# Setup vectors loaded as rows, weight splits and exp(k) times count on VectorE, a centred output projection, and weight gathers behind the first routed rows

### Which function is being tuned?

```python
# mixing layer
x1 = jnp.pad(x, ((0, 0), (1, 0), (0, 0)))[:, :-1, :]          # x here is layernorm(x)
r = jnp.einsum('btd,od->bto', x * r_mu + x1 * (1.0 - r_mu), Wr)  # k and v alike
wkv = _wkv(w, u, k, v)          # scans over time: A (decay), Bacc (growth)
#   out = A + jnp.exp(u + kt) * (vt * Bacc + ct)      ct: a count, max(t - 1, 0)
return jnp.einsum('btd,od->bto', jax.nn.sigmoid(r) * wkv, Wo)
# expert layer: 8 experts, 2 per token, F = 512, and a shared one
logits = flat @ gate_W.T
top_v, top_i = jax.lax.top_k(softmax(logits), 2)
g = silu(jnp.einsum('td,edf->etf', flat, w1_e)); u = jnp.einsum('td,edf->etf', flat, w3_e)
out_e = jnp.einsum('etf,efd->etd', g * u, w2_e)
routed = jnp.einsum('te,etd->td', gates, out_e)
return 0.5 * shared + 0.5 * routed
# whole
x = x + layernorm(mixing(layernorm(x)));  x = x + layernorm(experts(layernorm(x)))
```

### What does the change do?

Six small vectors and the gate weights are loaded as rows of one tile from ScalarE's queue and turned by one transpose, where five of the vectors were loaded as columns, one element per partition. The x loads come ahead of the weight loads; the weights come, and are split, in steps 2 to 6 rather than 1 to 4, and the image is written from steps 6 and 7 on. DVE in place of POOL does the 18 subtractions of the split, at the end of its steps, and the product of exp(k) and the count. The output projection's weight is centred over its output dimension, so the layer norm behind it needs no mean and no bias. The first weight gather is issued, and the other three only once the first slot's rows have landed.

```diff
             half = E // 2
-            return {1: range(0, E), 2: range(E, E + half), 3: range(E + half, 2 * E), 4: range(2 * E, SPLITS)}.get(t, ())
+            return range((t - 2) * half, min((t - 1) * half, SPLITS)) if 2 <= t <= 6 else ()
...
         def _(sp):
+            sp.dma_start(xcols(0), x_t[0]).then_inc(x_in[0], 16)
             for n, wd in enumerate((Wr_d, Wk_d, Wv_d, Wo_d)):
                 sp.dma_start(raw[:, n, :], wd).then_inc(w_small, 16)
-            sp.dma_start(xcols(0), x_t[0]).then_inc(x_in[0], 16)
-            sp.dma_start(gate_raw[:, :], gate_d).then_inc(w_small, 16)
-            for n, vd in enumerate((rmu_d, kmu_d, vmu_d)):
-                sp.dma_start(mu[:, n:n + 1], vd.rearrange("(d a) -> d a", a=1)).then_inc(w_small, 16)
-            sp.dma_start(wvec[:, :], w_d.rearrange("(d a) -> d a", a=1)).then_inc(w_small, 16)
-            sp.dma_start(uvec[:, :], u_d.rearrange("(d a) -> d a", a=1)).then_inc(w_small, 16)
...
-            for load, n in ((load_x, 1), (load_w13, 0), (load_w13, 1), (load_x, 2), (load_x, 3),
-                            (load_w13, 2), (load_x, 4), (load_w13, 3), (load_w13, 4)):
+            for load, n in ((load_x, 1), (load_x, 2), (load_x, 3), (load_w13, 0), (load_w13, 1), (load_x, 4)):
                 load(n)
...
+                if isinstance(t, int) and t in (3, 4, 5):
+                    load_w13(t - 1)
...
+                if isinstance(t, int) and t == 6:
+                    image_w2()
+                if isinstance(t, int) and t == 7:
+                    image_w13()
...
                 if within(b, NB):
-                    rsqrt(Own(pool, own["pool2"], 1, b, pool_passed), ln2_stats, b + 1,
-                          veps2[:, :], nmean2[:, :], rstd2[:, :], nbias2[:, :], ln2_rstd, J)
-                if within(m, NB):
-                    pool.wait_ge(exps_ready, m + 1)
+                    pool.wait_ge(ln2_stats, b + 1)
                     pool.sem_inc(pool_passed, 1)
-                    wait(pool, y_ready, m - 1)
-                    pool.sem_inc(pool_passed, 1)
-                    g.tensor_tensor(ekcnt[:, par, :], ek[:, par, :], cnt[:, :], ALU.mult).then_inc(ekcnt_ready, 1)
+                    g.tensor_tensor(rstd2[:, :], veps2[:, :], mhalf[:, 0:J], ALU.pow).then_inc(ln2_rstd, 1)
...
-                for n in splits(t):
-                    hi, lo, raw_w = weight(n)
-                    pool.wait_ge(hi_ready, n + 1)
-                    pool.sem_inc(pool_passed, 1)
-                    g.tensor_tensor(lo, raw_w, hi.bitcast(F32), ALU.subtract).then_inc(lo_ready, 1)
...
-            for at in range(WB):
+            fetch(0)
+            pool.wait_ge(xs_in[0], 16)
+            pool.sem_inc(pool_passed, 1)
+            for at in range(1, WB):
                 fetch(at)
...
+            act.dma_start(vrow[0:E, :], gate_d).then_inc(w_small, 16)
+            for n, vd in enumerate((rmu_d, kmu_d, vmu_d, w_d, u_d)):
+                act.dma_start(vrow[E + n:E + n + 1, :], vd.rearrange("(a d) -> a d", a=1)).then_inc(w_small, 16)
...
-                    norm(lambda j: an[:, j, :], ps_attn[:, :].rearrange("p (j d) -> p j d", d=D), rstd2, nbias2)\
-                        .then_inc(an_ready, 1)
+                    for j in range(J):
+                        last = s.activation(an[:, j, :], ps_attn[:, j * D:(j + 1) * D], ACT.Copy, scale=rstd2[:, j:j + 1])
+                    last.then_inc(an_ready, 1)
...
-            v.tensor_scalar(woT[:, :], bank[0][:, 3 * P:4 * P], 0.5, None, ALU.mult).then_inc(setup_dve, 1)
-            v.tensor_copy(gateT[:, :], bank[1][:, 0:E]).then_inc(setup_dve, 1)
+            v.tensor_reduce(wo_sum[:, :], bank[0][:, 3 * P:4 * P], AX_X, ALU.add).then_inc(setup_dve, 1)
+            dve.wait_ge(setup_dve, 11)
+            v.tensor_scalar(wo_mean[:, :], wo_sum[:, :], 1.0 / D, None, ALU.mult).then_inc(setup_dve, 1)
+            dve.wait_ge(setup_dve, 12)
+            v.tensor_scalar(woT[:, :], bank[0][:, 3 * P:4 * P], wo_mean[:, 0:1], 0.5, ALU.subtract, ALU.mult)\
+             .then_inc(setup_dve, 1)
...
+                def m_ekcnt():
+                    mix.did(v.tensor_tensor(ekcnt[:, bp, :], ek[:, bp, :], cnt[:, :], ALU.mult))
...
-                    v.tensor_scalar(veps2[:, :], mv2[:, :, 1], EPS, None, ALU.add)
-                    v.tensor_scalar(nmean2[:, :], mv2[:, :, 0], -1.0, None, ALU.mult).then_inc(ln2_stats, 1)
+                    v.tensor_scalar(veps2[:, :], mv2[:, :, 1], EPS, None, ALU.add).then_inc(ln2_stats, 1)
...
-                        (has_b, m_vb, m_aprev), (has_r, residual), (has_b, m_cnt), (has_r, (third_stats, 0)),
+                        (has_b, m_vb, m_aprev, m_ekcnt), (has_r, residual), (has_b, m_cnt), (has_r, (third_stats, 0)),
...
+                for n in splits(t):
+                    hi, lo, raw_w = weight(n)
+                    dve.wait_ge(hi_ready, n + 1)
+                    v.tensor_tensor(lo, raw_w, hi.bitcast(F32), ALU.subtract).then_inc(lo_ready, 1)
```

More of the change, by code:

```diff
@@ L128, in build @@
     XW = D + 2
+    VECS = E + 5
     NOWHERE = float(4 * TOK)
@@ L163, in build @@
         raw = sb("raw", [P, 4, P])
-        gate_raw = sb("gate_raw", [E, P])
+        vrow = sb("vrow", [VECS, P])
         mix_w = sb("mix_w", [P, 3, 2, P])
         woT = sb("woT", [P, P])
-        gateT = sb("gateT", [P, E])
-        mu = sb("mu", [P, 3])
+        wo_sum, wo_mean = sb("wo_sum", [P, 1]), sb("wo_mean", [P, 1])
+        vcol = sb("vcol", [P, VECS])
+        gateT, mu, wvec, uvec = vcol[:, 0:E], vcol[:, E:E + 3], vcol[:, E + 3:E + 4], vcol[:, E + 4:E + 5]
         omu = sb("omu", [P, 3])
-        wvec = sb("wvec", [P, 1])
-        uvec = sb("uvec", [P, 1])
         eu = sb("eu", [P, 1])
@@ L288, in build @@
         rk_psum, v_psum, exps_ready = sem("rk_psum"), sem("v_psum"), sem("exps_ready")
-        ekcnt_ready, y_ready, attn_psum, an_ready = sem("ekcnt_ready"), sem("y_ready"), sem("attn_psum"), sem("an_ready")
+        y_ready, attn_psum, an_ready = sem("y_ready"), sem("attn_psum"), sem("an_ready")
         xf_ready, xfT_psum, xfT_ready = sem("xf_ready"), sem("xfT_psum"), sem("xfT_ready")
@@ L304, in build @@
         fstats, frstd, fn_ready, res_ready = sem("fstats"), sem("frstd"), sem("fn_ready"), sem("res_ready")
-        own = {k: sem("own_" + k) for k in ("stats1", "ln3", "mix", "ln2", "route", "place", "table", "pool1", "pool3", "pool2",
+        own = {k: sem("own_" + k) for k in ("stats1", "ln3", "mix", "ln2", "route", "place", "table", "pool1", "pool3",
                                             "acc", "poolf")}
@@ L377, in load_w13, with image_w2, image_w13 @@
                       .then_inc(w13_in[n], 16)
-            for load, n in ((load_x, 1), (load_w13, 0), (load_w13, 1), (load_x, 2), (load_x, 3),
-                            (load_w13, 2), (load_x, 4), (load_w13, 3), (load_w13, 4)):
+            for load, n in ((load_x, 1), (load_x, 2), (load_x, 3), (load_w13, 0), (load_w13, 1), (load_x, 4)):
                 load(n)
[L383 to L392, removed]
+            def image_w2():
+                sp.dma_start(w2s[:, :, :], w2s_d.rearrange("n f d -> (n f) d").rearrange("(c f) d -> f c d", f=P))\
+                  .then_inc(w2s_in, 16)
+                for e in range(E):
+                    sp.dma_start(wimg_d[e * P:(e + 1) * P, 4 * F:WROW].rearrange("p (c d) -> p c d", d=D),
+                                 w2_d[e].rearrange("(c p) d -> p c d", p=P)).then_inc(w2_out, 16)
+            def image_w13():
+                sp.wait_ge(hi_ready, 2 * E)
+                sp.wait_ge(lo_ready, 2 * E)
+                for n, flat in enumerate((flat_h, flat_l)):
+                    sp.dma_start(wimg_d[:, 2 * F * n:2 * F * (n + 1)].rearrange("(e p) f -> p e f", p=P),
+                                 flat.bitcast(F32).rearrange("p (e f) -> p e f", e=E)).then_inc(split_out, 16)
             def load_f(n, par):
@@ L502, in _ @@
             pool.wait_ge(consts, CONSTS)
-            pool.dma_start(xs_d[E * REGION:ROWS, :].rearrange("(a p) d -> p a d", p=P),
-                           zrow[:, :].rearrange("p (a d) -> p a d", a=1).to_broadcast([P, E * H, XW]))\
-                .then_inc(padded_unused, 16)
             def rsqrt(me, stats_sem, count, ve, nm, rs, nb, done, width):
@@ L551, in step @@
                     scatter(0, 1 - par)
-                for n in splits(t):
-                    hi, lo, raw_w = weight(n)
-                    pool.wait_ge(hi_ready, n + 1)
-                    pool.sem_inc(pool_passed, 1)
-                    g.tensor_tensor(lo, raw_w, hi.bitcast(F32), ALU.subtract).then_inc(lo_ready, 1)
+                if isinstance(t, int) and t == 7:
+                    pool.dma_start(xs_d[E * REGION:ROWS, :].rearrange("(a p) d -> p a d", p=P),
+                                   zrow[:, :].rearrange("p (a d) -> p a d", a=1).to_broadcast([P, E * H, XW]))\
+                        .then_inc(padded_unused, 16)
                 for group in first_groups(t):
@@ L604, in _ @@
             s = nc.scalar
```

(27 more changed lines are left out.)

### What did one profiled run look like?

How to read it: one execution, slowest core, us unless ns; L and a number is a source line. 1 busy time by engine, 2 the same in 40 slices (tenths; PEclk the granted TensorE clock), 3 DMA queues, 4 the chain that set the end, 5 groups by cost and what they waited for, 6 DMA issues and landing times.

```text
span 863.3 us, 16532 instructions
## 1 busy us (share of the span) xinstructions
PE 693.0 (80%) x4587; PEld 583.9 (68%) x4587; DVE 487.6 (56%) x1718; ACT 345.0 (40%) x739; POOL 486.0 (56%) x510
## 2 busy tenths in 40 slices
PE   1456776767775361999999989999999999999992
PEld 1133333433432341999988989999999987888882
DVE  3878877776786651333433333443433427877874
ACT  3534544544443230334333334434334424445452
POOL 2965788888888764366655655666656641111111
PEclk9978979887876565999999999999999999999997
DMA  8759111111111227212388786212451204334331
GB/s 222 229 154 382 53 51 47 58 49 40 57 51 40 77 95 287 67 53 56 109 283 292 241 287 221 58 52 55 162 180 51 58 15 142 101 115 126 108 91 56
DMA packets 82941, 105.16 MB, mean 122 GB/s; under 512 B 16962, under 2 KB 66897, under 8 KB 79456
## 3 DMA queue, kind: packets, MB, share of 16 engines
q1 hardware_dynamic: 63776, 51.43, 19.5%
q0 software_dynamic: 19136, 53.41, 17.9%
HBM read 126.64 MB, written 38.83 MB: 192 GB/s over the span
## 4 chain that ended last, share of the span: by engine, by line
PE 51%; POOL 20%; issue 10%; DMA 8%; DVE 6%; SPq 2%; ACT 1%; POOLq 0%; ACTq 0%; DVEq 0%
POOL xs_rows L530 13%; PE bank L865 13%; PE bank L763 10%; PE bank L765 10%; PE bank L764 10%; PE bank L780 6%; POOL rstd L512 4%; DMA w13h<-expert_weights,wcol 3%; DMA w13l<-expert_weights,wcol 2%; PE bank L882 2%; POOL ekcnt L547 1%; DMA xs<-xs_rows 1%; DVE st L924 1%; POOL nbias L514 1%; SPq L365 1%
## 5 line engine op out<-in xcount | busy, mean ns | idle before, releaser
L584 POOL DMA_INDIRECT ys_rows<-raw,yrow x142 | 141.6, 997 | 142.5 <-ACT raw L709 115.4
L530 POOL DMA_INDIRECT xs_rows<-xf,idx x128 | 135.6, 1059 | 41.0 <-issue 38.8
L512 POOL TENSOR_TENSOR rstd<-veps,mhalf 128x4 f32<-128x4 f32 (+2 forms) x53 | 66.6, 1257 | 151.7 <-DVE nmean L1332 122.3
L696 ACT ACTIVATE xT<-bank 128x512 f32<-128x512 f32 x142 | 85.1, 599 | 93.3 <-PE bank L765 88.4
L1237 DVE TENSOR_TENSOR th<-bank,xT 128x512 f32<-128x512 f32 x72 | 49.8, 692 | 88.9 <-PE bank L765 87.1
L1237 DVE TENSOR_TENSOR ekcnt<-bank,xT 128x512 f32<-128x512 f32 x70 | 48.4, 691 | 84.8 <-PE bank L765 84.7
L763 PE MATMUL bank<-xsTh,w13h 128*128 128x256 f32 x288 | 86.0, 299 | 6.1 <-DMA w13h<-expert_weights,wcol 5.0
L763 PE MATMUL bank<-xsTh,w13l 128*128 128x256 f32 x280 | 82.6, 295 | 4.2 <-DMA w13l<-expert_weights,wcol 4.2
L765 PE MATMUL bank<-xsTh,w13h 128*128 128x256 f32 x288 | 82.2, 286 | 0.0
L764 PE MATMUL bank<-xsTl,w13h 128*128 128x256 f32 x288 | 82.2, 285 | 0.0
L765 PE MATMUL bank<-xsTh,w13l 128*128 128x256 f32 x280 | 79.1, 283 | 0.0
(11 more groups left out here) (168 smaller groups left out, 1661.3 us busy)
## 6 DMA issues: line engine op xcount, KB each, us to landing
xs<-xs_rows SPq DMA_DIRECT2D x71, 130.0 KB, 2.3
stage<-ys_rows SPq DMA_DIRECT2D x16, 512.0 KB, 4.2
x_all<-in_L_attn_x_dram SPq DMA_DIRECT2D x16, 256.0 KB, 6.5
stage<-in_L_ffn_w_e_dram SPq DMA_DIRECT2D x4, 1024.0 KB, 7.6
expert_weights<-w13h SPq DMA_DIRECT2D x1, 4096.0 KB, 12.7
expert_weights<-w13l SPq DMA_DIRECT2D x1, 4096.0 KB, 23.2
xfT_batches<-xfT SPq DMA_DIRECT2D x16, 256.0 KB, 2.1
xfT<-xfT_batches SPq DMA_DIRECT2D x16, 256.0 KB, 2.6
```

Source lines behind the costliest of these rows:

```text
L512: me.did(g.tensor_tensor(rs, ve, mhalf[:, 0:width], ALU.pow))
L530: pool.indirect_dma_start(xs_d[:, :], bass.IndirectOffsetOnAxis(ap=idx[:, q, k * J + j:k * J + j + 1], axis=0), xf[:, q, j, :], None).then ...
L584: pool.indirect_dma_start(ys_d[:, :], bass.IndirectOffsetOnAxis(ap=yrow[:, at, j:j + 1], axis=0), ys[:, at % 2, j * D:(j + 1) * D], None, ...
L696: s.activation(sg[n], ps_g[n][:, :], ACT.Silu).then_inc(silu_ready, 1)
```

### What were the times without the change?

| | |
|---|---|
| profiled execution | 865.11 us, span 863.3 us |
| busy PE, DVE, ACT, POOL | 693.0, 487.6, 345.0, 486.0 us |
| chain that ended last | PE 51%, POOL 20%, issue 10%, DMA 8%, DVE 6% |
| POOL scatters L530 | 128, 135.6 us busy, mean 1059 ns |
| 80 to 320 us, of each 40 us | POOL 29.3 to 33.5 busy, DVE 22.5 to 32.3, PE 18.7 to 30.4 |
| 400 to 600 us, of 200 us | PE 192.43 busy at granted clock 1.00 |

### What did the forecast say?

The prediction took POOL to bound the steady steps. From 867.7 us it took 24 for these steps, 10 for the start and 5 between the stages, and added 5 of image stall: about 834 us, range 818 to 849.

### What happened to the run time?

The kernel now needs 3.5% less time.

The changed kernel takes 836.82 us (median of 4 runs, 833.13 to 840.38), against 867.41 us before on the same chip: a ratio of 0.9648, 95% interval 0.9598 to 0.9698, or 30.6 us less. The execution profiled took 840.38 us, the longest of the four.

What follows compares the result with a forecast made beforehand.

Steps and rivals of the forecast that it cites:

- POOL bounds the steady steps: First stage's steady steps: POOL hardly waits for anybody in a 16.2 us step, its chain running to the last scatters.
- 24 us in all: Steady steps of the first stage: each falls from 16.2 to about 14.3 us, over 13 or 14 steps.
- the product's whole 1.43 us: POOL's steady step: the product with the count leaves it, saving 1.43 us per step with its gap.
- a bias product of 0.4 us: POOL's steady step: one bias product with its wait goes, saving about 0.4 us per step.
- The count of 13.3 us for VectorE's own round: Steady steps: VectorE's own round takes some 13.3 us, just below POOL's, after gaining 0.68 us per step.
- The start: Setup and first steps: rows land some 7 us sooner, x too; the first steps end about 10 us sooner.
- DVE's wait of 6.81 us: Setup: VectorE waited 6.81 us for vectors loaded as columns; as rows they should land some 7 us sooner.
- 12 us of DVE against 9 us of its slowing: First steps: 18 subtractions cost VectorE about 12 us; its slowing while POOL did them had cost about 9.
- The stall by the weight image: First stage: the image's 8 MB share DMA engines with scatters and transposed activations, taken as 5 us lost.
- The hand-over: Between the stages: first slot's rows take 5 us beside one gather, not 10.53 beside four; 5 us gained.
- The way by which it could have become slower: Steady steps: VectorE bounds at over 16 us while image writing stalls scatters, about 875 us; slower given 0.04.

### Why was the prediction right, and where its terms were not?

The main cause of the 30.6 us is what the change took from POOL's queue in the steady steps of the first stage: from batch 4 to batch 12, counted from first scatter to first scatter, a step took 16.02 us and now takes 14.61. With the output projection not centred, and nothing else undone, it takes 15.45 us and the first down matmul of the expert stage comes 9.9 us later (845.43 us in all); with the product of exp(k) and the count alone back on POOL it takes 15.33 us and that mark comes 6.6 us later (842.05 us). The two losses add to 1.56 us a step, against 1.41 gained, and to 16.4 of the 30.3 us at the mark.

The rest is in four smaller parts. At the same mark the zero fill at the start together with column loads cost 4.8 us, four gathers in place of one 4.3, weights ahead of x 3.8, and the splits on POOL 3.7. Each is one execution, and two executions of the same instructions differed by 2.35 us just before that mark, so these sizes are rough. All six parts add to 33.1 us of 30.3 there; by the whole times, each against the kernel before that ran beside it, they add to 29.3 us of 30.6. So nothing large is left over in sum. Not tried by themselves were the later steps of the splits and the first x ahead of the square weights: at the first scatter, 14.1 us earlier, the undone parts account for 9.5 (6.9 for the fill with columns and 3.9 for weights ahead of x, less 1.2 that the splits on DVE cost there).

Point by point:

- That POOL bounds the steady steps, and that relieving it is the largest gain, was right. The prediction took 16.2 us for a step, as the full steps show (16.02), and 1.9 us off it over 13 or 14 steps, 24 us in all. Measured were 1.41 us off each of the eight steps from batch 4 to batch 12. The last three steps, in which the pipeline empties, gained 0.82 us each, and the first four 2.2 us together once the image is written late (63.1 us before, 60.9). That is 16.0 us in place of 24. The term that was mis-sized is the product's whole 1.43 us, of which 0.72 was gained in a full step. POOL stayed the bound, waiting 2.5 us for DVE in eight steps, but its other work got longer: of 11.0 us that left POOL in eight steps, 3.2 went back into the scatters (71.9 us for 64, against 68.7), 1.9 into waits for DVE, 0.7 into the bias products. Centring the projection, taken as a bias product of 0.4 us, was worth 0.84. The count of 13.3 us for VectorE's own round is borne out by no row.
- The start was forecast 10 us sooner and came 14.1 us sooner at the first scatter. That columns were slow was half right: DVE's wait of 6.81 us for them was read as the price of loading columns, but columns alone delayed TensorE's first transpose by 2.0 us (7.53 against 5.51 us), and with the 1 MB zero fill back at the start it came at 13.78 us. The prediction did not notice that the change moves this fill to step 7. The Trainium skill, in "DMA: Bandwidth & Descriptors", section "Rules for kernel authors", says that a strided or non-contiguous last dimension becomes one descriptor per element; five columns of 128 single elements agree with that, with 1080 packets under 512 B in the first 30 us against 365 with rows.
- The splits were taken at 12 us of DVE against 9 us of its slowing, so at a loss of 3 us. At the first scatter it was a loss of 1.2 us. What was missed is that the last splits would also stand between the first scatters: with them on POOL the steps from batch 0 to batch 4 took 5.0 us longer, so the move gained 3.7 us at the first down matmul. The slowing itself is plain: the same product took 1.76 us while POOL subtracted and 0.68 us otherwise. The Trainium skill's "SBUF — State Buffer", section "SBUF: two separate sides", says that GpSimd and a VectorE instruction with two inputs from SBUF share a pair of ports and that whichever starts first holds it for a whole instruction; these two times agree with that.
- The stall by the weight image was forecast at 5 us. Writing the image late shortened batch 0 to batch 4 by 6.4 us, and the whole by 5.6 (831.23 us). In these steps ScalarE's waits for the scatters to land fell with it, from 12.7 to 6.0 us.
- The hand-over was forecast at 5 us and was 5.7: the first rows took 4.46 us beside one gather, where they had taken 10.53 beside four.
- The way by which it could have become slower, VectorE at over 16 us a step while the image stalls the scatters, came for two steps only: those beside the image took 16.95 and 19.84 us, with ScalarE waiting 5.21 and 7.46 us for scatters to land. VectorE was not the bound of the full steps, which averaged 14.61 us; it was 113.88 of 145 us busy from 145 to 290 us, against 106.94 before.

That 834 us lies so near 836.8 is in part luck, since errors met: the steady steps were overrated by 8 us (24 against 16.0) and the stall underrated by 1.4 (5 against 6.4), while the start was underrated by 4.1 (10 against 14.1), the hand-over by 0.7, and the last batch's scatters, 0.9 us shorter, were not in the sum.

### What carries over to other kernels?

An instruction that leaves a saturated queue can be worth less than its own length though that queue stays the bound: look at what the engine that takes it over does to the first one's other instructions, here 11.0 us moved and 5.8 gained. Take a step's length as a mean over many steps of a first-to-last mark, not from one pair of rows, and count apart the steps in which the pipeline fills and empties. When small loads are late, look at which large transfer is in flight with them before blaming their shape, and when a large write is moved away from one place, ask whose landings it will meet in the next.

### What was not expected of the hardware?

A scatter's own time on POOL goes with what DVE does: in the steady steps it is 0.96 to 1.9 us for the same 128 rows (0.96 us at 193.57 us, and 1.89 us at 194.84 us, where DVE began a scan of 1.22 us at 194.74 us). Of the changed kernel's 128 scatters nine ran while DVE did the product of exp(k) and the count; they took 1.29 to 1.89 us. The other 119 took 1.06 us on average, as all 128 had before.

Element-wise loads were cheap alone and dear in company: five columns cost 2.0 us by themselves, and 6.3 us more beside a fill of 1 MB. Rows beside the fill were not tried.

In the profiled execution of the changed kernel TensorE's granted clock fell three times in the second stage, each time behind waits for gathers. The windows from 400 to 415 us (busy us, matmuls, granted clock, DMA share, GB/s), and the wait from 395 to 420 us:

```profile
400.00:405.00 5.00, 5.00 (x45) 1.00 0.90 295
405.00:410.00 5.00, 3.02 (x26) 0.98 0.94 338
410.00:415.00 5.00, 5.00 (x33) 0.67 0.92 323
```

```profile
PE bank L762 <- DMA w13l<-expert_weights,wcol: 2.0, 1, 2.0
```

At a granted clock of 0.67, a stretch at both of its levels of 1.2 and 2.4 GHz, 33 matmuls were done where 45 had been. From the first down matmul to the last the second stage took 357.8 us in this execution, 352.2 before and 351.0 to 354.2 in the eight other kernels. The kernel before waited 2.1 us for a gather between 435 and 440 us and its granted clock stayed at 1.00, so what decides it stays open.
